# One row queue per expert, tiles run when full, and routing and combining beside the tiles

## What was changed

The batches come in four stages of 3, 4, 5 and 4, and in two parts (the first three stages, and the last one). Each expert has in each part one queue of rows in `sorted_x` with a fixed capacity. A stage's tiles are those that are full when it has arrived; only a part's last stage runs the partly filled ones, and 7 blank tiles at most stand in for those that a part doesn't need. A table `tile_row` tells where each tile starts, and the sync queue loads tiles singly from it into eight slots, up to seven ahead. Instead of filling all of `sorted_x` with blanks, 128 blank rows are scattered behind the end of each queue, after the part's records. There are three routings (3, 9 and 4 batches); the third one, and the tables of stages 2 and 3, are made beside iterations 0 to 2. The mixer pieces of batch -1 run beside iteration 0, so that mixers run in iterations 0 to 16 of 18. GpSimd makes two of the weights' low halves, and it does the sums (first 12 batches) and the final additions (all batches) of the combining, in quads 27 to 33 and after the last tile.

```diff
-    GROUP_B = (4, 8, 4)
-    NT = [-(-(n * TOPK + E - 1) // 8) * 8 for n in SG]
-    TILES, QUADS = sum(NT), sum(NQ)
+    STAGE_B = (3, 4, 5, 4)
+    PARTS = ((0, 1, 2), (3,))
+    ROUTES = ((0,), (1, 2), (3,))
+    CAP = (8192, 4096)
+    def tiles_by(s):
+        pairs = TOPK * S * (B0[s + 1] - PB0[PART_OF[s]])
+        return pairs + E - 1 if s in LAST_STAGE else (pairs - E + 1) // 8 * 8
+    PT0 = [sum(tiles_by(s) for s in LAST_STAGE[:n]) for n in range(len(PARTS) + 1)]
+    TILE0 = [0] + [PT0[PART_OF[s]] + tiles_by(s) for s in range(NSTAGES)]   # 0 16 48 103 142
+    TILES = TILE0[-1]
+    ITERS = -(-TILES // 8)
+    FIN_QUAD = -(-PT0[1] // QT) + 1
...
         def experts_schedule(fori, step):
-            for it in range(2):
-                iteration(it, True, it, None)
-            with fori(2, B - 2) as it:
-                iteration(it, False, it, None)
-            for it in range(B - 2, FIN_FIRST):
-                iteration(it, True, it, None)
-            for it in range(FIN_FIRST, ITERS):
-                iteration(it, True, None, it - FIN_FIRST)
+            for it in range(3):
+                iteration(it, True)
+            with fori(3, FIN_QUAD // 2) as it:
+                iteration(it, False)
+            for it in range(FIN_QUAD // 2, ITERS):
+                iteration(it, True)
+        def mix_beside(it):
+            return it - 1 if not isinstance(it, int) or it <= B else None
...
-                sp.dma_start(x_quad[:, slot, :],
-                             sx_v[g][bass.ds(q, 1)].rearrange("a p n -> (a p) n")
-                             ).then_inc(s_q[slot], 16)
+            def load_tile(i, k, part, reuse):
+                sp.reg_load(row_of[k % 4], tile_row[0:1, bass.ds(i, 1)])
+                row = sp.snap(row_of[k % 4], ...)
+                if reuse:
+                    sp.wait_ge(s_fh, i - 7)
+                sp.dma_start(x_slots[:, k, :], sorted_x[part][bass.ds(row, P)]
+                             ).then_inc(s_q[k], 16)
+            def stage_scattered(s):
+                sp.wait_ge(s_scb, B0[s + 1])
+                sp.wait_ge(s_te, s + 1)
+                if s in LAST_STAGE:
+                    sp.wait_ge(s_blk[PART_OF[s]], 16 * E)
+                    sp.wait_ge(s_empty, 16 * len(PARTS))
...
 # GpSimd
+            for e in range(POOL_LO):
+                expert_lo(e)
             for q in range(QUADS):
+                s = next((s for s in range(1, NSTAGES) if done < B0[s + 1] * S * TOPK), None)
+                if s is not None:
+                    left = B0[s + 1] * S * TOPK - done
+                    due = (TILE0[s] - (5 if s < NSTAGES - 1 else 21)) // QT
+                    burst = -(-left // max(due - q, 1))
+                    for n in range(min(burst, left)):
+                        scatter(done)
+                        done += 1
                 scatter_y(q)
+                b = 2 * (q - FIN_QUAD)
+                if 0 <= b - 2 < FIN_IN:
+                    add_x(b - 2)
+                    add_x(b - 1)
+                if 0 <= b < FIN_IN:
+                    sum_pairs(b)
+                    sum_pairs(b + 1)
+            for b in range(FIN_IN, B):
+                add_x(b)
...
 # VectorE, before the tiles
+            place_first(1)
+            place_last(1)
+            mixer_constants()
+            expert_lo(4)
+            expert_lo(5)
+            number_tiles(1)
+            find_tiles(1)
+            mixer_ready()
             expert_lo(6)
             expert_lo(7)
...
-            for n in range(32):
-                mixer_piece(-1, n)
+            def late_route(n):        # beside iteration 0; late_tiles beside 1 and 2
+                if n == 0:
+                    choose_first(r)
+                elif n == 2:
+                    choose_second(r)
+                elif n == 10:
+                    place_first(r)
+                elif n == 13:
+                    place_last(r)
...
 # TensorE
-            for g in range(GROUPS):
-                turn_all(G0[g], G0[g + 1])
-                count(g)
+            for r in range(len(ROUTES) - 1):
+                turn_all(ROUTE_B[r], ROUTE_B[r + 1])
+                count(r)
+            turn_all(ROUTE_B[-2], B)
-            for n in range(16):
-                mixer_piece(-1, n)
+                if ends and i == 2:
+                    count(len(ROUTES) - 1)
```

More of the change, by code:

```diff
@@ new lines, in recurrent_moe_block @@
+    PARTS = ((0, 1, 2), (3,))
+    PART_OF = [n for n, stages in enumerate(PARTS) for _ in stages]
+    PB0 = [B0[stages[0]] for stages in PARTS] + [B]
+    LAST_STAGE = [stages[-1] for stages in PARTS]
+    ROUTES = ((0,), (1, 2), (3,))
+    ROUTE_B = [B0[r[0]] for r in ROUTES] + [B]
+    RT = [S * (ROUTE_B[r + 1] - ROUTE_B[r]) for r in range(len(ROUTES))]
+    RT_MAX = max(RT)
+    CAP = (8192, 4096)
+    assert all((PB0[n + 1] - PB0[n]) * T + P <= CAP[n] for n in range(len(PARTS)))
+    def tiles_by(s):
+        pairs = TOPK * S * (B0[s + 1] - PB0[PART_OF[s]])
+        return pairs + E - 1 if s in LAST_STAGE else (pairs - E + 1) // 8 * 8
@@ L137, in scratch, with seg_at @@
             at[0] += n
-            assert at[0] <= 3 * BATCH_ROWS
+            assert at[0] <= SLOTS * BATCH_ROWS
             return v if len(shape) == 1 else v.rearrange("p (a b) -> p a b", a=shape[0])
+        mean, var, var_eps, std, rstd, nbias, newton, apart = (scratch(NS) for _ in range(8))
         stats = scratch(NS, 6)
         tri_f = scratch(2 * P)
[L143 to L153, removed]
+        cmp_at = at[0]
+        same_m, first_m, second_m, rest_m, running_m, before_m = (scratch(RT_MAX * E)
+                                                                  for _ in range(6))
+        max1_m, max2_m, gap_m = (scratch(RT_MAX) for _ in range(3))
+        codes = scratch(TOPK * RT_MAX)
+        late_logits = scratch(RT[-1] * E)
+        to_i = scratch(NS + E + BLANKS + COLS + 1).bitcast(I32)
+        SEGS = E * NSTAGES + len(PARTS)
+        queue, filled = scratch(NSTAGES, E), scratch(NSTAGES, E)
+        queue_0, filled_0 = scratch(len(PARTS), E), scratch(len(PARTS), E)
+        base_e, ends_e, diff_e = (scratch(E) for _ in range(3))
+        seg_first, seg_to = scratch(SEGS), scratch(SEGS)
+        seg_step = scratch(2 * E + 1)
+        ends = scratch(NSTAGES)
+        part_0 = scratch(len(PARTS))
+        ints_e = scratch(E).bitcast(I32)
+        place_no, ints_no = scratch(COLS), scratch(COLS).bitcast(I32)
+        def seg_at(s):
+            return E * s + PART_OF[s]
         XT, GP, UP, HT, YP, MA, MB, MC = range(8)
@@ L184, in recurrent_moe_block @@
         s_lg = sem("logits_ready")
+        s_lgl = sem("late_logits_kept")
         s_r = sem("route_steps")
@@ L381, in y_in, with x_in @@
+            def x_in(b):
                 if b < FIN_IN:
[L382 to L385, removed]
-                else:
[L387 to L391, removed]
@@ L436, in _, with combine_before @@
-            assert quad + 2 + (FIN_IN - 1) // 2 >= QUADS - 1
-            for b in range(FIN_IN + 2, B):
+                             x_back(b)).then_inc(s_out[b % SLOTS], 16)
+            def combine_before(i):
+                if i == QT * FIN_QUAD + 11:
+                    for b in range(SLOTS):
+                        y_in(b)
+                for b in range(0, FIN_IN, 2):
+                    if i == at_step(b) + 7:
+                        x_in(b)
+                        x_in(b + 1)
+                    if i == at_step(b) + 11:
+                        result_out(b)
+                        result_out(b + 1)
+                    if i == at_step(b) + 12 and b + SLOTS < FIN_IN:
+                        y_in(b + SLOTS)
+                        y_in(b + SLOTS + 1)
@@ new lines, in _ @@
+            for e in (POOL_LO - 1, E - 1):
+                wait_expert_lo(sp, e)
+            for s in range(NSTAGES):
+                stage_scattered(s)
+                first, end, part = TILE0[s], TILE0[s + 1], PART_OF[s]
+                whole = -(-first // 8) * 8 if s else 8
+                for i in range(first, min(whole, end)):
+                    load_tile(i, i % 8, part, s > 0)
+                rolled = min(end // 8, (QT * FIN_QUAD + 11) // 8)
+                with sp.Fori(whole // 8, rolled) as it:
+                    for k in range(8):
+                        load_tile(8 * it + k, k, part, True)
+                for i in range(rolled * 8, end):
+                    combine_before(i)
+                    load_tile(i, i % 8, part, True)
@@ L514, in scatter_y @@
             def scatter_y(q):
-                g = next(g for g in range(GROUPS) if q < Q0[g + 1])
                 if q >= 2:
@@ L713, in y_out, with expert_step @@
                                scale=w_slot[:, bass.ds(t, 1)]).then_inc(s_fye, 1)
-            def expert_step(i, k, ends, mix, fin):
+            def expert_step(i, k, ends, it):
                 def beside(slot):
-                    if mix is not None:
-                        mixer_piece(mix, 4 * k + slot)
```

(162 more changed lines are left out.)

566 lines of the change are left out of this document (260 added, 306 removed).

## The computation

```python
def mixer(x):                                  # H = 256, K = 7
    xn = (x - mean) * rsqrt(var + 1e-05) * norm_gamma + norm_beta
    g, v = split(xn @ in_w + in_b, 2)
    g = sigmoid(g)
    v = causal_dwconv(v, dw_w, dw_b) + ssm(v, log_decay, mix_w, mix_b)  # scan, then @ mix_w
    return x + (g * v) @ out_w + out_b

def moe(x):                                    # E = 8, HIDDEN = 512
    logits = x @ Wr
    top_vals, top_idx = top_k(logits, 2)
    rw = softmax(top_vals)
    h = silu(x @ Wg[e]) * (x @ Wu[e])          # for each expert e
    return sum over the 2 experts of rw * (h @ Wd[e]) * DEPTH_SCALE

xn = layernorm(x)
out = x + mixer(xn) * silu(moe(xn))
```

## The kernel as it stood

| what | us |
|---|---|
| median of 3 runs | 690.62 (690.62 to 690.74) |
| the profiled execution | 690.76 |
| its span in the profile | 689.0 |
| TensorE (PE) busy | 611.8 (89%) |
| VectorE (DVE) busy | 508.7 (74%) |
| ScalarE (ACT) busy | 421.7 (61%) |
| GpSimd (POOL) busy | 326.2 (47%) |

### Profiler output for the unedited kernel

How to read it: one execution, slowest core, us unless ns; L and a number is a source line. 1 busy time by engine, 2 the same in 40 slices (tenths; PEclk the granted TensorE clock), 3 DMA queues, 4 the chain that set the end, 5 groups by cost and what they waited for, 6 DMA issues and landing times.

```text
span 689.0 us, 14755 instructions
## 1 busy us (share of the span) xinstructions
PE 611.8 (89%) x3814; PEld 539.4 (78%) x3815; DVE 508.7 (74%) x1137; ACT 421.7 (61%) x938; POOL 326.2 (47%) x301
## 2 busy tenths in 40 slices
PE   2674528999999999999999999999999999999980
PEld 2574416888888888888888988888888888888870
DVE  5687768687777777687777868687777868476754
ACT  3583525675766666575766667575766656566651
POOL 3277473477777764566565533232323324233340
PEclk9999999999999999999999999999999999999995
DMA  8976941111212121111111111110111121168765
GB/s 203 337 223 192 365 141 33 40 60 60 66 59 62 55 75 39 52 51 51 51 51 50 63 31 35 31 35 31 31 35 48 35 93 41 62 197 243 227 182 201
DMA packets 56352, 67.80 MB, mean 98 GB/s; under 512 B 8576, under 2 KB 37888, under 8 KB 56320
## 3 DMA queue, kind: packets, MB, share of 16 engines
q1 hardware_dynamic: 47360, 48.71, 23.8%
q0 software_dynamic: 8960, 18.70, 8.4%
HBM read 34.16 MB, written 33.22 MB: 98 GB/s over the span
## 4 chain that ended last, share of the span: by engine, by line
PE 87%; issue 4%; DVE 4%; DMA 2%; ACT 1%; SPq 1%; POOL 0%; POOLq 0%; DVEq 0%
PE bank L1379 20%; PE bank L1207 15%; PE bank L1208 15%; PE bank L1209 15%; PE bank L1369 10%; PE bank L1310 4%; PE bank L1224 3%; PE bank L1343 2%; PE bank L1216 2%; PE bank L1262 1%; DMA dn_w<-y_tok 1%; DMA acc_gates<-in_L_attn_out_w_dram 1%; SPq L354 1%; DVE acc_gates L1027 1%; ACT xn L559 1%
## 5 line engine op out<-in xcount | busy, mean ns | idle before, releaser
L522 POOL DMA_INDIRECT y_tok<-work,to_row x152 | 174.0, 1145 | 273.0 <-ACT work L711 258.5
L501 POOL DMA_INDIRECT sorted_x<-xn,rows x128 | 142.9, 1116 | 60.5 <-issue 37.8
L1379 PE MATMUL bank<-dn_w,hid_t 128*128 x1216 | 160.8, 275 | 0.8 <-ACT work L711 0.7
L1379 PEld LDWEIGHTS bank<-dn_w,hid_t 128*128 128x128 f32 x1216 | 147.8, 192 | 1.2 <-issue 1.2
L1027 DVE SCALAR_TENSOR_TENSOR acc_gates<-vpad,params,acc_gates 128x512 f32<-128x512 f32 (+1 forms) x192 | 143.3, 746 | 4.9 <-ACT acc_gates L638 3.4
L1207 PE MATMUL bank<-gu_w,xhl 128*128 x304 | 133.3, 438 | 0.1
L1181 DVE TENSOR_TENSOR work<-work,bank 128x512 f32<-128x512 f32 x152 | 104.5, 687 | 36.9 <-PE bank L1209 19.6
L739 ACT ACTIVATE hid_t<-bank 128x512 f32<-128x512 f32 x152 | 90.6, 596 | 64.8 <-PE bank L1369 62.6
L1208 PE MATMUL bank<-gu_w,xhl 128*128 x304 | 120.8, 397 | 0.0
L1209 PE MATMUL bank<-gu_w,xhl 128*128 x304 | 120.8, 397 | 0.0
L1125 DVE TENSOR_TENSOR xhl<-bank,xhl 128x128 fp32r<-128x128 f32 x152 | 43.8, 288 | 93.1 <-ACT xhl L702 91.8
(11 more groups left out here) (156 smaller groups left out, 828.7 us busy)
## 6 DMA issues: line engine op xcount, KB each, us to landing
work<-sorted_x SPq DMA_DIRECT2D x38, 266.0 KB, 2.7
y<-y_tok SPq DMA_DIRECT2D x12, 512.0 KB, 4.3
sorted_x<-blank SPq DMA_DIRECT2D x4, 1330.0 KB, 16.7
sorted_x<-blank SPq DMA_DIRECT2D x2, 2394.0 KB, 17.5
xn<-in_L_attn_x_dram SPq DMA_DIRECT2D x8, 512.0 KB, 7.1
acc_gates<-in_L_attn_x_dram SPq DMA_DIRECT2D x16, 256.0 KB, 4.7
out_dram<-acc_gates SPq DMA_DIRECT2D x16, 256.0 KB, 2.6
y_tok<-work,to_row POOLq DMA_INDIRECT x152
```

Source lines behind the costliest of these rows:

```text
L501: pool.indirect_dma_start(sorted_x[g], bass.IndirectOffsetOnAxis(ap=rows[:, k, t:t + 1], axis=0), records[:, t, :], None).then_inc(s_sc[b ...
L522: pool.indirect_dma_start(y_tok[g], bass.IndirectOffsetOnAxis(ap=to_row[:, t:t + 1], axis=0), y_ring[:, t % RING * D:(t % RING + 1) * D], None
L1379: last = mm(banks[YP][:, 0:D], hid_t[:, par, n * P:(n + 1) * P], dn_w[:, bass.ds(w + n * D, D)], start=(n == 0), stop=(n == HB - 1))
```

## Expected

The prediction took TensorE to bound the kernel where the change acts. It summed 690.6 - 28.4 - 26 + 10 + 1 = 647 us, then 645 us with a little for a better head; 8 times in 10 between 632 and 661 us.

## On the chip

The edit saved 1.6% of the run time.

The changed kernel takes 679.20 us (median of 4, 677.48 to 681.24) against 690.64 us (690.62 to 690.74) before: a ratio of 0.9836, 95% interval 0.9818 to 0.9854. That is 11.4 us less, where 45 to 46 us less was forecast, and it lies above the range of 632 to 661 us. The profiled execution took 678.04 us.

The account below looks back on a forecast made before the run.

Parts of the forecast that it names:

- Ten tiles are worth 28.4 us: Tile loop: 142 tiles run instead of 152, all ten saved on TensorE's chain, 28.4 us less.
- The tile loop starts near 82 us instead of 108: Head: third routing and first mixer pieces run beside iteration 0, so the tile loop starts 26 us earlier.
- The late routing costs about 4 us in iteration 0: Iteration 0: stalls behind VectorE's routing give back 4 us of the earlier start.
- the moved mixer pieces 6: Iteration 0: the first batch's mixer pieces, moved out of the head, come back as projections costing 6 us.
- The tail gets 1 to 2 us longer: After the last product: the 20.6 us tail stays, but final additions on GpSimd may add 1 to 2 us.
- a better head: Head: a little taken off the sum of 647 us, giving the forecast of 645 us.
- The feared starvation by single tile loads: Tile loop: loads queued behind scatters and early combining starve TensorE, 0.8 us more per tile, about 760 us; slower 0.04.

## Looking back

### Why the prediction was wrong

**The main cause of the measured outcome.** The kernel became faster because it runs 142 tiles instead of 152, and each tile is 2.84 us on TensorE's chain. With seven blank tiles put back the kernel took 700.9 us, slower than the 690.6 of before. The time fell by 11.4 us only, since more than half of what the tiles (28.4 us) and the earlier start (10.9 us) won was given back on VectorE and GpSimd, which the new side work loads: 17.6 us in five iterations and 5.7 us in the tail. Another 3.5 us are the first batch's mixer pieces and the late routing in iteration 0.

**Ten tiles are worth 28.4 us: right.** A tile without a mixer still takes 2.84 us, a mixer iteration 30.65 (30.76 before), and the seven blank tiles put back cost 21.7 us, where 7 x 2.84 are 19.9.

**The tile loop starts near 82 us instead of 108: wrong, the largest miss.** The start of before was right (107.37 us in the trace), though the end from which it was worked out is the last tile but one's; the 82 us came from no row. The first turn came at 96.49 us: 10.9 us sooner, not 26. The first batch's mixer pieces left the head as forecast, which is 8.3 us (99.07 to 107.37). The low halves, the last of VectorE's work ahead of the tiles, ended only 5.3 us sooner (93.75 against 99.07). The third routing was counted as if the head ended without it, but of the 10.8 us that TensorE waited for it before, its own choice on VectorE took about 4 us (84.33 to 88.2). In the rest VectorE finished the second routing's tables, waited 2.4 us for high halves from ScalarE, and made two low halves. What was left was VectorE's list (a second routing over 36 blocks instead of 32, its tables, the low halves) and the order around it: ScalarE normalised the last four batches only behind the second routing's choice, so that the last experts' high halves began at 82.84 us. With these batches normalised first, the first turn was at 92.40 us; with the tables of stage 1 moved into iteration 0 as well, at 87.59 us. VectorE's list then runs without a break up to its end; what else would have brought the start to 82 us no run shows. The first tile's load, which ran beside mixer pieces before, is now in the open too: 2.7 us from the last low half (93.75 us) to the first turn. These three make the 10.9 us: 8.3 + 5.3 - 2.7.

**The late routing costs about 4 us in iteration 0, and the moved mixer pieces 6: the sum too large, the place wrong.** Iteration 0 took 26.23 us, 3.5 more than eight tiles alone. The tables for the later stages, in iterations 1 and 2, have no term in the prediction, and those iterations took 38.26 and 34.02 us, 11.0 us more than two of 30.65. The tables' chain of short, linked operations stood in the first half of the iteration, where VectorE has little idle time (1.9 of 15.3 us in iteration 3, against 5.0 in the second half); TensorE waited 3.8 us for it in iteration 1, and then ran its next products at half speed. With the same operations in the second half of the iteration, in four pieces, the two iterations took 31.07 and 30.78 us and the kernel 667.9 us, 11.3 us less.

**The early combining has no term: wrong, 6.6 us.** The prediction puts the first 12 batches' sums and additions, moved to GpSimd beside full iterations, at nothing, without a reason. Iterations 14 to 16 were longer by 1.6, 2.1 and 2.9 us. While GpSimd sums and adds whole batches, VectorE's operations with both inputs in SBUF are held up (taps 944 ns on average, against 769 with a quarter of GpSimd's work). With that quarter alone (three quarters of the early sums and additions left out) the three iterations took 30.66, 30.62 and 28.20 us, with VectorE's and ScalarE's own share of the combining unchanged. The Trainium skill, page "SBUF — State Buffer", section "Who interferes with whom", says that a VectorE instruction with two SBUF inputs contends with a GpSimd instruction that reads SBUF, and one with at most one SBUF input outside the two-port modes doesn't. By that rule the trace agrees: the operations with an input in PSUM kept their 680 ns, and in the changed kernel the taps took 744 ns where they met no sum or addition of GpSimd and 1545 ns where they ran beside one.

**The tail gets 1 to 2 us longer: the direction right, the size wrong.** The stretch from the last product on the chain of waits to the end went from 20.6 to 26.3 us. The slower additions are the small part, 1.6 us. GpSimd was now the last engine at work, and the span ended 7.7 us after its last addition, when GpSimd's closing DRAIN of 9.7 us was over; before, it ended 2.8 us after VectorE's. With the four additions back on VectorE the stretch was 19.7 us, and the span ended 2.7 us after the last one.

**The sum.** From the forecast of 645 us to the profiled 678.0 are 33.0 us. The earlier start (26 forecast, 10.9 measured) makes +15.1, iteration 0 (10 and 3.5) -6.5, iterations 1 and 2 +11.0, iterations 14 to 16 +6.6, the tail (1 and 5.7) +4.7, and the 2 us taken off for a better head +2: together 32.9.

**The feared starvation by single tile loads didn't come.** Its 0.8 us per tile came from no row. TensorE's waits of the changed kernel from 96 to 200 us (engine, line, what for, us in total, times, longest) name a load once, for the first tile:

```profile
PE bank L1525 <- DMA work<-sorted_x: 9.3, 1, 9.3
PE bank L1389 <- DVE work L1363: 5.8, 3, 3.8
...
```

From 520 to 645 us, beside the early combining, no load is among them, and iterations 3 to 13 took 30.65 us each.

### What to carry to other kernels

Price side work by the place where it lands, not by an engine's busy share: VectorE was 74% busy over the span and had little idle time in the first half of an iteration, and moving two chains of linked operations to the second half, in pieces, was worth 11.3 us, as much as the whole change. An idle GpSimd wasn't free for elementwise work while VectorE worked from SBUF (6.6 us here), and as the last engine at work it cost 5.0 us at the end. A head gets shorter by its longest list only: follow the chain after the removed step before counting the step as won.

### What the runs showed of the hardware

**A stall costs more than its wait.** Mean granted clock of TensorE by iteration (window, length, busy us and count of each engine, granted clock, share and GB/s of the DMA), iterations 1 to 3 of the changed kernel:

```profile
122.72:160.98 38.26, 33.98 (x199) 28.70 (x198) 29.33 (x66) 20.13 (x46) 28.08 (x28) 0.91 0.21 65
160.98:195.00 34.02, 31.67 (x200) 27.03 (x199) 27.43 (x66) 19.77 (x45) 23.24 (x22) 1.00 0.21 59
195.00:225.64 30.64, 30.64 (x199) 27.00 (x198) 23.80 (x46) 20.11 (x45) 20.83 (x19) 1.00 0.21 59
```

and iteration 2 in the run with seven more blank tiles:

```profile
161.20:198.26 37.06, 34.54 (x199) 29.33 (x198) 27.78 (x66) 19.77 (x45) 23.58 (x22) 0.91 0.18 54
```

After the wait of 3.8 us in iteration 1 the products took 0.43 us each for about 5 us, in place of 0.23: the lower of the two levels, 1.2 in place of 2.4 GHz (the granted clock is 0.54 from 145 to 150 us, and 1.00 from 150 to 155). In iteration 2 a shorter chain of the same kind was followed by such a stretch in one profile (37.06 us, mean granted clock 0.91, after a wait of 2.0 us) and not in another (34.02 us, 1.00, after 1.8 us). That can explain why the four executions of the changed kernel differ by 3.8 us, and those with the tables moved by 0.4 us: by mean granted clock the former rank as 677.48 us at 0.982, 678.04 at 0.979, and 680.37 and 681.24 at 0.976, and the latter all lie at 0.983 or 0.984. No run tested it by itself. The Trainium skill, page "TensorE: Matmul & The Clock Gate", section "What's actually happening", gives 1.2 GHz as the level of an idle array; the trace agrees, with a granted clock of 0.50 from 660 us to the end, where TensorE has no product.

**The end waits for GpSimd's DRAIN.** After GpSimd's last addition (to 668.51 us) and the last store, about 5 us pass without work on any engine and, from 671 us on, without DMA traffic. What lasts until then is the closing instruction of GpSimd's program, a DRAIN on its sequencer, which doesn't count as busy. Here it is (line, sequencer, operation, count, shortest, median and longest in ns, start in us), one line from each trace: the changed kernel, the kernel with the last additions on VectorE, and the kernel before:

```profile
L82 POOLq DRAIN  x1: 9735/9735/9735, 666.2 to 666.2; - x1
L82 POOLq DRAIN  x1: 8623/8623/8623, 653.0 to 653.0; - x1
L64 POOLq DRAIN  x1: 9438/9438/9438, 670.6 to 670.6; - x1
```

In the changed kernel it ends at 675.95 us, 7.4 us after the last addition and 0.2 us before the span's end. With the last additions on VectorE it is only 1.1 us shorter, but it is over at 661.63 us, before VectorE's last addition ends (667.70); before the change it was over at 680.07 us, and the last addition ended at 686.23. VectorE's own DRAIN took 0.73 us in these two. What GpSimd does in its DRAIN no run shows.
